# DLRM tower on one core: ids spread one table at a time, the first ids by TensorE, the two late tables in a row, layer 2 of tile 2 between the two halves of the last products

**Profile.** One profiled execution on the slowest core, in us unless ns is written; L12 is line 12 of the kernel. 1 busy time (PEld: TensorE's weight loads), 2 busy tenths in 40 slices (PEclk: granted clock), 3 DMA queues, 4 the chain that ended last, 5 costly groups with the idle time before them and its releaser, 6 DMA issues.

```text
span 117.3 us, 3363 instructions
## 1 busy us (share of the span) xinstructions
PE 100.5 (86%) x1458; PEld 84.0 (72%) x1458; DVE 61.0 (52%) x84; ACT 56.7 (48%) x109; POOL 66.0 (56%) x69
## 2 busy tenths in 40 slices
PE   4909996999999999999967999957999699886892
PEld 4807884678777678779946889946998589676690
DVE  1199966999999999960069400253002610203401
ACT  5169459999999999866212121111222024000230
POOL 2777777688787787777777776777740000000000
PEclk9995899999999999999999999997699999999999
DMA  1799999999999999211211211221220000000000
GB/s 39 211 243 350 292 254 257 239 240 251 243 238 251 264 219 215 70 50 45 71 52 45 60 52 50 60 57 45 57 60 6 0 6 0 0 6 6 0 0 1
DMA packets 5708, 13.50 MB, mean 115 GB/s; under 512 B 1919, under 2 KB 2175, under 8 KB 5566
## 3 DMA queue, kind: packets, MB, share of 16 engines
q1 hardware_dynamic: 3710, 9.23, 31.6%
q0 software_dynamic: 1984, 4.07, 13.5%
HBM read 13.29 MB, written 0.00 MB: 113 GB/s over the span
## 4 chain that ended last, share of the span: by engine, by line
PE 46%; DVE 22%; issue 13%; DMA 11%; SPq 3%; ACT 2%; DVEq 0%
PE ps_gram L305 14%; DMA table_raw<-in_tbl 11%; PE ps_h L344 10%; DVE onehot L555 9%; DVE table_lo L545 6%; PE ps_gram L282 6%; PE ps_h L369 5%; DVE gramT L571 3%; PE ps_h L282 3%; DVE z L580 2%; PE ps_tp L292 2%; PE ps_z L282 2%; PE ps_z L316 2%; PE ps_tp L369 1%; PE ps_h L339 1%
## 5 line engine op out<-in xcount | busy, mean ns | idle before, releaser
L251 POOL DMA_INDIRECT rows<-in_tbl,ids_sb x62 | 65.2, 1051 | 20.2 <-issue 18.6
L555 DVE TENSOR_TENSOR onehot<-ids_bc,ps_h 125x1536 fp32r<-125x1536 int16 (+1 forms) x22 | 36.1, 1675 | 3.8 <-DMA ids_bc<-in_ids_lookup 3.8
L282 PE MATMUL ps_gram<-onehot,table_hi 125*128 125x512 f32 x72 | 30.0, 436 | 4.4 <-ACT table_hi L439 3.1
L282 PE MATMUL ps_gram<-onehot,table_lo 125*128 125x512 f32 x72 | 27.3, 395 | 0.3 <-DVE table_lo L545 0.3
L282 PEld LDWEIGHTS ps_gram<-onehot,table_hi 125*128 125x128 f32 x72 | 14.4, 202 | 10.5 <-DVE onehot L555 3.6
L475 ACT COPY featT<-ps_tp 128x512 f32<-128x512 f32 (+3 forms) x18 | 9.5, 537 | 22.7 <-PE ps_tp L292 22.7
L305 PE MATMUL ps_gram<-featT 128*26 128x26 f32 x1024 | 16.2, 221 | 2.1 <-issue 1.8
L305 PEld LDWEIGHTS ps_gram<-featT 128*26 128x26 f32 x1024 | 15.1, 148 | 3.7 <-issue 2.5
L448 ACT ACTIVATE away<-ids_bc,vnr 125x512 f32<-125x512 int16 (+1 forms) x22 | 14.4, 711 | 5.0 <-DMA ids_bc<-in_ids_lookup 5.0
L282 PEld LDWEIGHTS ps_gram<-onehot,table_lo 125*128 125x128 f32 x72 | 13.7, 190 | 3.5 <-DVE table_lo L545 1.0
L344 PE MATMUL ps_h<-zT,w 127*128 127x128 f32 x96 | 13.5, 300 | 1.3 <-DVE zT L587 1.1
(11 more groups left out here) (52 smaller groups left out, 63.8 us busy)
## 6 DMA issues: line engine op xcount, KB each, us to landing
table_raw<-in_tbl SPq DMA_DIRECT2D x11, 448.0 KB
w<-in_W SPq DMA_DIRECT2D x6, 256.0 KB, 9.5
ids_bc<-in_ids_lookup SPq DMA_DIRECT2D x1, 1152.0 KB, 10.9
rows<-in_tbl,ids_sb POOLq DMA_INDIRECT x62, 7.1
table_raw<-in_tbl SPq DMA_DIRECT2D x11, 52.0 KB
ids_bc<-in_ids_lookup SPq DMA_DIRECT2D x2, 128.0 KB, 4.9
denseT<-in_denseT SPq DMA_DIRECT2D x1, 256.0 KB, 12.8
b2w<-in_b2w SPq DMA_DIRECT2D x1, 256.0 KB, 8.3
```

The lines of the kernel that those rows point to most:

```text
L251: nc.gpsimd.indirect_dma_start(out=rows[:, t % ROWB, n, :], out_offset=None, in_=tables[f], in_offset=bass.IndirectOffsetOnAxis(ap=ids_sb[ ...
L282: last = nc.tensor.matmul(table_bank[k][:, at:B], (table_hi, table_lo)[part][:, k % 2, c, :], onehot[:, k % 2, c, at:B], start=n == 0, sto ...
L555: nc.vector.tensor_tensor(onehot[:, k % 2, c:end, at:B], ids_bc[0:VK, k, at:B].rearrange("k (o b) -> k o b", o=1).broadcast_to(part), vnr_ ...
```

**Timings so far.**

- median of three runs: 118.9 us
- the profiled execution, its own time: 119.11 us
- its span, first to last instruction: 117.3 us
- mean granted TensorE clock: 0.971 of full
- PE busy: 100.5 us (86%), 1458 instructions
- DVE busy: 61.0 us (52%)
- ACT busy: 56.7 us (48%)
- POOL busy: 66.0 us (56%)
- moved by DMA: 13.50 MB

**Task.**

```python
e = jnp.stack([tbl_0[ids[:, 0]], tbl_1[ids[:, 1]], ..., tbl_25[ids[:, 25]]], axis=1)   # 512 x 26 x 128
combined = jnp.concatenate([e, r_dense_x[:, None, :]], axis=1)                          # 512 x 27 x 128
interact = jnp.einsum('bfd,bgd->bfg', combined, combined)
z = interact[:, _TRIU_I, _TRIU_J]                                                       # 512 x 351
h = jnp.concatenate([z, r_dense_x], axis=1)
h = jnp.maximum(h @ W_top1 + b_top1, 0.0)                                               # 479 -> 512
h = jnp.maximum(h @ W_top2 + b_top2, 0.0)                                               # 512 -> 256
y = h @ W_top3                                                                          # 256 -> 1
```

**Modification.**

1. **Ids.** The spread of k = 0 by DMA goes. DVE casts the first ids from `ids_sb` into `ids_r` (L620 of the changed kernel), PE multiplies them, broadcast over 128 columns, with the identity and so writes them into all partitions of two PSUM banks, one read by DVE and one by ACT (L276 to L282, eight matmuls). This stands behind four of the twelve idle matmuls at the start. The other ten spreads are DMAs of their own, each issued behind the table before it; `denseT` comes behind table 3, and the tables stand one place further ahead of the weights. `copy_dense` on ACT moves from k = 2 to k = 5.
2. **Groups.** `GROUPS_AFTER` puts the groups 0 to 4 behind the next lookup (groups 5 to 7 stay).
3. **Late tables.** Lookup 10 stands behind the second products of tile 0, DVE prepares table 10 right behind table 9, the bank of lookup 10 is now `ps_h1[0]`, and all of layer 1 of tile 0 follows `transpose_z(0)`. Groups 9 to 11 are transposed behind `layer2(0)`, group 13 behind the pairs of tile 1, the dense part of tile 1 behind the second products of tile 1.
4. **Tail.** Both last groups come right behind the pairs of tile 2; `layer2(2)` stands between the halves of the products of tile 3; the dense part of tile 3 behind them; the four and the six idle matmuls and the wait for `finish(2)` go.

```diff
-GROUPS_AFTER = {1: [0], 2: [1], 3: [2], 4: [3, 4], 6: [5], 7: [6], 8: [7]}
+GROUPS_AFTER = {2: [0], 3: [1], 4: [2], 5: [3, 4], 6: [5], 7: [6], 8: [7]}
...
-        later_bank = [ps_h2_bank, ps_z[:, :, :].rearrange("d c p -> d (c p)")]
+        first_bank = [ps_h1[0][:, :, :].rearrange("d t p -> d (t p)"), ps_h2_bank]
+        later_bank = [ps_h2_bank, ps_h1[0][:, :, :].rearrange("d t p -> d (t p)")]
...
-            def spread_ids(a, b, sem):
-                sp.dma_start(ids_bc[:, a:b, :].rearrange("p k b -> p (k b)"),
-                             ids_lookup[:, a * B:b * B].broadcast_to([P, (b - a) * B])).then_inc(sem, 16)
+            def spread_ids(k):
+                sp.dma_start(ids_bc[:, k, :], ids_lookup[:, k * B:(k + 1) * B].broadcast_to([P, B])).then_inc(bc_in[k - 1], 16)
...
-            spread_ids(0, 1, bc_in[0])
             load_table(0)
-            spread_ids(1, 2, bc_in[1])
+            spread_ids(1)
             load_table(1)
-            spread_ids(2, NL, bc_in[2])
+            spread_ids(2)
             load_table(2)
+            spread_ids(3)
+            load_table(3)
+            spread_ids(4)
             sp.dma_start(denseT[:, :, :], denseT_in.rearrange("d (t p) -> d t p", p=P)).then_inc(dense_in, 16)
             for c in range(ZC + 1):
-                load_table(RAW + c)
+                load_table(RAW + 1 + c)
+                spread_ids(RAW + 2 + c)
                 load_w1(c)
             for c in range(C1 // 2):
-                load_table(RAW + ZC + 1 + c)
+                load_table(RAW + ZC + 2 + c)
+                spread_ids(RAW + ZC + 3 + c)
                 load_w2(c)
...
+            def broadcast_first_ids():
+                pe.wait_ge(ids_r_ready, 1)
+                for bank in first_bank:
+                    for t in range(TILES):
+                        last = nc.tensor.matmul(bank[:, t * P:(t + 1) * P], ids_r[:, t:t + 1].broadcast_to([P, P]),
+                                                ident_r[:, :], start=True, stop=True)
+                    last.then_inc(first_ids, 1)
...
-            keep_busy(WARM)
+            keep_busy(WARM // 3)
+            broadcast_first_ids()
+            keep_busy(WARM - WARM // 3)
...
             gram(0, 1)
-            layer1_dense(0, 0)
-            transpose_group(FIRST[2])
+            lookup(FULL + 1)
             transpose_z(0)
-            pairs(0, 0)
-            transpose_group(FIRST[2] + 1)
-            lookup(FULL + 1)
-            layer1_dense(0, 1)
-            pairs(0, 1)
+            dense(0)
+            pairs(0)
             gram(1, 0)
             layer2(0)
-            transpose_group(FIRST[2] + 2)
+            for n in range(FIRST[2], FIRST[3] - 1):
+                transpose_group(n)
+            gram(1, 1)
             dense(1)
-            gram(1, 1)
-            transpose_group(FIRST[2] + 3)
+            transpose_group(FIRST[3] - 1)
             transpose_z(1)
+            pairs(1)
             transpose_group(FIRST[3])
-            pairs(1, 0)
-            pairs(1, 1)
             gram(2, 0)
...
-            pairs(2, 0)
-            pairs(2, 1)
-            transpose_group(FIRST[3] + 3)
-            layer2(2)
-            dense(3)
-            pe.wait_ge(y_ready, TILES - 1)
-            keep_busy(4, h2_thirds)
-            transpose_group(FIRST[3] + 4)
+            pairs(2)
+            for n in range(FIRST[3] + 3, FIRST[4]):
+                transpose_group(n)
             t = TILES - 1
             gram(t, 0)
+            layer2(t - 1)
             gram(t, 1)
-            keep_busy(6, h2_thirds)
+            dense(t)
...
-            for k in range(1, FULL + 1):
+            for k in range(1, NL):
                 table(k)
             transpose_gram(0)
             pack_pairs(0)
             copy_zT(0)
-            table(FULL + 1)
             finish(0)
```

More of the change, by code:

```diff
@@ L106, in build @@
         vnr = sb("vnr", [P, VC])
+        ids_r = sb("ids_r", [P, TILES], fp32r)
         table_raw = sb("table_raw", [VK, RAW, VC, D])
@@ L133, in build @@
         ps_h2 = [ps_h2_bank[:, 0:N2]] * (TILES - 1) + [ps_tp[1][:, 0:2, :].rearrange("p a b -> p (a b)")]
-        later_bank = [ps_h2_bank, ps_z[:, :, :].rearrange("d c p -> d (c p)")]
+        first_bank = [ps_h1[0][:, :, :].rearrange("d t p -> d (t p)"), ps_h2_bank]
+        later_bank = [ps_h2_bank, ps_h1[0][:, :, :].rearrange("d t p -> d (t p)")]
         table_bank = [ps_gram[:, k % 2, :] for k in range(FULL)] + later_bank
         ids_in = sem("ids_in")
-        bc_in = [sem(f"bc_in_{i}") for i in range(3)]
+        bc_in = [sem(f"bc_in_{k}") for k in range(1, NL)]
+        ids_r_ready = sem("ids_r_ready")
+        first_ids = sem("first_ids")
         dense_in = sem("dense_in")
@@ L183, in packed, with ids_ready, ids_of @@
             return z[:, t % 2, GAT[g]:GAT[g + 1]].rearrange("p (j i) -> p j i", i=GPITCH[g])
-        def bc_ready(k):
-            return bc_in[min(k, 2)], 16
+        def ids_ready(k, reader):
+            return (first_ids, reader + 1) if k == 0 else (bc_in[k - 1], 16)
+        def ids_of(k, reader):
+            at = first_tile(k) * P
+            return first_bank[reader][0:VK, :] if k == 0 else ids_bc[0:VK, k, at:B]
         block = ctx.enter_context(nc.Block())
@@ L226, in _ @@
             sp.dma_start(b2w3[:, :, :].rearrange("p a n -> p (a n)"), b2w3_in.broadcast_to([P, 2 * N2])).then_inc(small_in, 16)
-            for k in range(RAW + ZC + 1 + C1 // 2, NL):
-                load_table(k)
+            load_table(NL - 1)
             sp.wait_ge(y_ready, TILES)
@@ L332, in layer1_dense @@
                     pe.wait_ge(w1_in, 16 * (ZC + 1))
-                    if half == 1:
-                        pe.wait_ge(table_done, NL)
+                    pe.wait_ge(table_used, NL)
                 else:
@@ L351, in dense, with pairs @@
                 layer1_dense(t, 1)
-            def pairs(t, half):
+            def pairs(t):
                 pe.wait_ge(zT_done, t + 1)
-                for c in range(ZC):
-                    layer1_pairs(t, half, c)
+                for half in range(2):
+                    for c in range(ZC):
+                        layer1_pairs(t, half, c)
             def layer2(t):
@@ L441, in write_away @@
             def write_away(k):
-                act.wait_ge(*bc_ready(k))
+                act.wait_ge(*ids_ready(k, 1))
                 if k >= 2:
@@ L447, in write_away @@
                     c = VC - ACHUNKS[k] + a
-                    nc.scalar.activation(away[:, k % 2, a, at:B], ids_bc[0:VK, k, at:B], ACT.Abs,
+                    nc.scalar.activation(away[:, k % 2, a, at:B], ids_of(k, 1), ACT.Abs,
                                          scale=-1.0, bias=vnr[0:VK, c:c + 1]).then_inc(away_done, 1)
@@ L495, in _ @@
                 write_onehot(k)
-                if k == 2:
+                if k == 5:
                     copy_dense()
@@ L509, in _ @@
             write_onehot(FULL + 1)
+            copy_group(FIRST[2] - 1)
             copy_table(FULL)
-            copy_group(FIRST[2] - 1)
-            copy_group(FIRST[2])
+            copy_table(FULL + 1)
             relu1(0, 0)
-            copy_group(FIRST[2] + 1)
-            copy_table(FULL + 1)
             relu1(0, 1)
-            copy_group(FIRST[2] + 2)
-            copy_group(FIRST[2] + 3)
-            copy_group(FIRST[3])
+            for n in range(FIRST[2], FIRST[3]):
+                copy_group(n)
             relu1(1, 0)
             relu1(1, 1)
+            copy_group(FIRST[3])
             copy_group(FIRST[3] + 1)
@@ L548, in write_onehot @@
             def write_onehot(k, c):
-                dve.wait_ge(*bc_ready(k))
+                dve.wait_ge(*ids_ready(k, 0))
                 if k >= 2:
@@ L554, in write_onehot @@
                 part = [VK, end - c, B - at]
+                row = vnr[0:VK, c:end] if k == 0 else vnr_ps[:, c:end]
                 nc.vector.tensor_tensor(
                     onehot[:, k % 2, c:end, at:B],
-                    ids_bc[0:VK, k, at:B].rearrange("k (o b) -> k o b", o=1).broadcast_to(part),
-                    vnr_ps[:, c:end].rearrange("k (c o) -> k c o", o=1).broadcast_to(part),
+                    ids_of(k, 0).rearrange("k (o b) -> k o b", o=1).broadcast_to(part),
+                    row.rearrange("k (c o) -> k c o", o=1).broadcast_to(part),
                     ALU.is_equal).then_inc(onehot_dve, 1)
@@ L613, in _ @@
             nc.vector.tensor_copy(ident_r[:, :], ident[:, :]).then_inc(ident_r_ready, 1)
+            dve.wait_ge(ids_in, 16)
+            nc.vector.tensor_copy(ids_r[:, :], ids_sb[:, :, LOOKUP[0]]).then_inc(ids_r_ready, 1)
             dve.wait_ge(vnr_copied, 2)
```

10 lines of the change are left out of this document (2 added, 8 removed).

**After the run.** Change in run time: -5.6%.

| | before | after |
|---|---|---|
| median of four runs, us | 118.64 (117.69 to 121.32) | 112.02 (110.97 to 113.38) |
| ratio | | 0.9437 [0.9321, 0.9554] |
| profiled execution, us | 119.11 | 113.38 |
| span, us | 117.3 | 111.5 |
| mean granted clock | 0.971 | 0.985 |

The change is faster by 5.6%. The forecast was 110.7 us, within 108.6 to 114.8. The profiled execution is the slowest of the four: it holds one stretch at 1.2 GHz that the other three (112.22, 111.81 and 110.97 us, mean clock 1.00) do not have.

A forecast was written before the change was run, and what follows sets the result against it. Bounds: DVE up to 51.55 us, PE in pieces to 70.07, then a loop of products, packing and layer 1 with gaps. Gains 1.2 + 3.7 - 0.6 + 1.46 + 2.6 = 8.4 from 119.1 gave 110.7 us, range 108.6 to 114.8.

The forecast's parts named there:

- A: Table stage up to the first products (51.55): gain 1.2 us, between a loss of 0.3 and a gain of 2.6.
- B: Late tables in a row, 51.55 to 70.07: 18.52 us becomes 14.8, gain 3.7 us (0 to 3.9).
- C: Moved groups 9, 10 and 13 and tile 1's dense part: net loss 0.6 us (0 to 1.5).
- D: Pairs of tile 1: less idle time before them keeps the clock full, 4.40 to 2.94 us, gain 1.46 or nothing.
- E: Tail, end of tile 2's pairs to end of last products: 9.73 to 7.2 us, gain 2.6, including the 1.50 hole.
- Rival 1: Table stage: gathers become the bound, PE idles before groups 6 and 7, a 1.2 GHz stretch follows; 113.7 us, chance 0.16.
- a new stretch at the low clock: Anywhere on PE: new low clock stretches were named as a sign that the prediction is wrong; no size given.
- its wait for ACT: Tail, before the last products: PE does two small groups, then waits for ACT's ReLU and copies, 1.15 us.
- rival 2: Pairs of tile 1: the clock falls as before, 112.2 us; chance 0.11.
- Rival 3: Last products: the 1.50 us hole stays, 112.2 us; chance 0.11.
- Rival 4: Table loads: small spreads hold SP's queue and each table comes later; slower, 127 us at 3.0 a spread; chance 0.05.
- the estimate of 4.6 us a cycle of loads: Table stage: table, weight piece, gathers and a spread take 4.6 us at 245 GB/s; seven cycles lose 0.8, covered by lead.

The follow-up runs named there:

- experiment 5: Changed kernel with layer 2 of tile 2 ahead of the last products, both halves back to back, no idle matmuls: 112.80 us, ratio 0.9511.
- experiment 1: Changed kernel with gathered groups 5 to 7 transposed one lookup later: 110.08 us, ratio 0.9347; repeated on another chip 110.97 us, 0.9443.
- Experiment 3: Changed kernel with the old order of late tables, groups 9 to 13 and dense parts of tiles 0 and 1: 115.93 us, ratio 0.9825.
- Experiment 4: Changed kernel with the old tail (layer 2 ahead, wait for DVE, idle matmuls, last halves together): 115.71 us, ratio 0.9786.
- experiment 2: Changed kernel with the old ids spreads and queue order: 112.52 us, ratio 0.9497; the same on experiment 1: 111.65 us, 0.9475.
- experiment 6: Changed kernel with layer 2 of tile 1 and group 14 ahead of tile 2's products, whose halves stand back to back: 118.18 us, one execution.
- experiment 8: experiment 7 with groups 11, 12, 14, 15 behind the transposes of z and dense parts between the halves: 107.34 us, ratio 0.9121.
- experiment 7: experiment 1 with layer 2 of tiles 0 and 1 moved into the gap behind the next tile's second half: 108.71 us, ratio 0.9231.

**Why the prediction was right, and where a term failed.**

The sum of the prediction was 8.4 us; the profiled executions differ by 119.11 - 113.38 = 5.73. Term by term, with "start of the first products" as the border of A:

| term | predicted | measured | from |
|---|---|---|---|
| A, table stage | 1.2 | -1.1 here, 0.3 at full clock | 51.55 to 52.66; 51.26 in experiment 5 |
| B, late tables in a row | 3.7 | 3.5 | 52.66 to 67.69 is 15.0, before 18.5 |
| C, groups and dense parts | -0.6 | -0.9 | first products of tile 1 to the end of the second, and group 13 |
| D, clock in tile 1 | 1.46 | 1.46 | 2.94 against 4.40 |
| E, tail | 2.6 | 2.9 | 94.97 to 101.81 is 6.84, before 9.73 |

With A at 0.3 the terms make 7.3, so 119.11 - 7.3 = 111.8 us, among the three executions at full clock (110.97 to 112.22).

**A is the step that failed.** The prediction let group 7's rows decide ("Group 7's last gather is issued at 43.2", there at 48.8 to 51.1) and worked out no landing for groups 5 and 6. PE asked for group 6 at 43.5 (46.2 in the kernel before), and its last gather, issued by 37.4, landed 8.21 us later. That landing time was in the prediction's own rows, 7.2 to 8.6 around 36 us; it was not set against the moment at which PE would be there. After this wait PE was late enough for group 7 to be there in time, so the bound that was worked out never came to bear. At full clock PE waited 3.65 us for rows (0.58 + 1.03 + 2.04, experiment 5), and A came out at 0.3, inside its stated bounds (a loss of 0.3 to a gain of 2.6); with the groups later it is 2.1 to 2.5 (experiment 1). The 0.58 is for group 4, one of those of which the prediction says that they cost nothing.

The size of DVE's lead was off as well, 3.54 us instead of 2.6. SP issued table 0 0.47 us earlier, not 0.2, and ACT cast it at 6.22, not 7.73, so the cast no longer hid the earlier one-hot: the split of table 0 stands right behind it, 1.25 us earlier.

**Rival 1 was half the truth.** It had the mechanism ("PE stands idle before groups 6 and 7, and a stretch at 1.2 GHz follows"), with groups 5 and 6 in place of 6 and 7. All of it came in the profiled execution, and with it one of the prediction's own signs of being wrong, a new stretch at the low clock: 113.38, predicted 113.7. In the other three the wait is there, as far as experiment 5's profile speaks for them, and the low clock is not.

**B, C and E were right** in place and nearly in size. Experiment 3 gives the middle 3.9 us by the medians. Of its 3.35 in the profiled executions (115.49 - 51.42 against 113.38 - 52.66, behind the start of the products), some 1.26 is the clock in tile 0 (2.76 for a half that takes 1.50 at full clock). Experiment 4 gives the tail 3.7 by the medians. Of its 3.9 in the profiled executions (20.5 from the end of the pairs of tile 2 to the last instruction, against 16.5), 1.82 is the hole and some 0.6 the clock behind it; its one execution at full clock, 115.12, lies 3.3 above the middle one of the changed kernel's three, 111.81. Two sums of the prediction are slightly off and change nothing: the parts of its wait for ACT make 1.23 us, not 1.15 (1.15 was measured), and rival 1 with rival 2 or 3 ends near 115.2, not 114.9, so above the range.

**D was right by its number, not by its reason.** The prediction argued that a shorter idle time would keep the clock up. The old order kept it up in that place too (experiment 3), and the new order lost it there once (experiment 2), which is what rival 2 said. What the profiles show is that low stretches follow gaps in which PE stands idle; which of the gaps, and why, stays open.

**Rival 3 was wrong, and the hole is what the prediction read in it.** Experiments 4, 5 and 6 bring it back with 256 short matmuls in one run, with and without idle matmuls, in tile 3 and in tile 2; with 1.9 us or more of longer instructions between the halves it was absent in each profile, and with 1.5 it was 0.37 (experiment 8). That it is instructions that came late is the reading that is left: the engine waited for nothing that the profile shows. It is not shown directly, but the instruction queue speaks for it. The prediction put its packet together with the hole; it is ahead of it. A packet of that queue ran at 103.84 (kernel before), 100.65, 97.41 and 88.19 (experiments 4, 5 and 6), each time 0.6 to 1.2 us before PE fell still, and PE went on 2.4 to 2.7 us behind it. In the changed kernel a packet ran at 97.75, and then PE was in layer 2, with 8 matmuls in 2.0 us.

The Trainium skill (Runtime: NRT & Kernel Launch, Instruction fetch mechanics) calls the cost of such a crossing "mostly hidden". If that reading of the hole is right, these runs fit the word "mostly": eleven packets of that queue ran in the kernel before, and behind one of them PE stood still for 1.50 us.

**Rival 4 was wrong.** In the changed kernel ten spreads of 128 KB among the tables cost the DMA engines no more than their bytes (249 GB/s against 245), and ACT's casts waited for none of the loads. The rule of the Trainium skill that wants small transfers coalesced (DMA: Bandwidth & Descriptors, Rules for kernel authors) was no guide here: nine spreads in one DMA made table 2 late, and in pieces they did not. The same rule of the Trainium skill puts the size under which overhead prevails at 64 KB, and that page's fit of 2.0 us plus bytes is for DMAs that GpSimd issues. The spreads have 128 KB and are issued by SP. Yet the estimate of 4.6 us a cycle of loads against DVE's 4.48 was a fair warning that the loads have no margin: in experiments 1 and 8 they took 1.1 and 1.8 us of DVE's lead, in experiment 7 hardly any.

**What to carry to other kernels.**

A stage that starts earlier is worth only as much as the next thing it needs is early: when an engine gains 3 us, set the landing of every transfer that stands in the path against the new moment of its use, all of them, not the last one. On an engine that works in order, put what isn't needed yet behind a place where the engine waits anyway; moving the gathered groups to a later place took 112.02 to 110.08 and 110.97, and moving layer 2 and the later groups into such waits as well took it to 107.34. And in a kernel like this one, put something longer into the middle of a long run of very short instructions: 256 matmuls of 26 columns in a row cost a hole of 1.5 to 1.8 us here, and with 1.9 us of other work in between they did not.

**What the hardware showed that was not expected.**

- The hole in a run of 256 matmuls of 26 columns: 1.50 us before, 1.82, 1.48 and 1.82 in experiments 4, 5 and 6. It starts after 188 and 200 traced matmuls in tile 3 and only 3 short of the end in tile 2, so it doesn't sit at a fixed count; a packet of the instruction queue runs 0.6 to 1.2 us ahead of it each time.
- The low clock comes behind one gap or another from kernel to kernel, and in the changed kernel in one execution of four, at a cost of 1.26 to 2.0 us: in the pairs of tile 1 (4.57 and 4.40 us for 2.94), in half the pairs of tile 0 (2.76 for 1.50), in lookup 8, and in tile 2 (4.93 for 2.94).
